# One transformer layer on one core: values' products, keys' distance products, the low-rank norms and the causal sums rearranged

### What is the reference?

```python
# 1. cross attention over 1601 keys, head width 32
q, k, v = heads(layernorm(x) @ WQ.T + bq), heads(ctx @ WK.T + bk), heads(ctx @ WV.T + bv)
scores = where(mask == 0, 1e-9, q @ k.T / sqrt(32))
x = x + merge(softmax(scores) @ v) @ WO.T + bo
# 2. self attention over 64 keys, with distances
scores = (q @ k.T + rel_q + rel_k) / sqrt(32)
#   rel_q[l, r] = q[l] . dist_emb[l - r + 511],  rel_k[l, r] = k[r] . dist_emb[l - r + 511]
x = x + layernorm(merge(softmax(scores) @ v) @ Wo + bo + hidden) * gamma + beta
# 3. f = layernorm(x);  h = rmsnorm(f, g1)   (both with eps 1e-5)
c = h @ w_down;  q, k, v = rope(c @ wq), rope(c @ wk), c @ wv      # width 256, head width 16
f = f + merge(softmax(causal(q @ k.T / 4)) @ v) @ w_up
x = x + f + experts(rmsnorm(f, g2))      # 8 experts, 2 a token
```

### What does the change do?

Four things are changed. (1) The values' products of a pair: before, three matmuls of 64 columns for each of 13 key tiles; after, the high half of the probabilities is multiplied with both halves of the values in one matmul of 128 columns, for all tiles, and then its low half with the high half of the values in 64 columns. The first group waits for the high transpose alone. The two results lie beside each other in PSUM: ScalarE scales the second into `out_low`, and VectorE, in a new step after the maxima, scales the first and adds it. (2) The padded keys `kp` are laid out so that the 64 columns that a key distance product reads are neighbours; they are written with a stride in return. (3) Layernorm and RMS norm of the low-rank stage share one variance; `g1` is multiplied into `w_down` by ScalarE. (4) The causal sums come from a column of ones behind each head's values.

```diff
@@ iteration / batch_steps (cross attention)
+    added = [("D", p - 2)] if read else []
+    return (read + [("S", p)] + low + [("M", p)] + added + list(jobs[:1]) + list(early) + list(jobs[1:2]) + [("E", p)]
...
@@ cross_attention, ScalarE outputs
-                    if p % NP == 0:
-                        act.wait_ge(out_free, a.b + 1)
+                    if n >= 2:
+                        act.wait_ge(o_read, 2 * (n - 1))
                     for h in range(2):
-                        nc.scalar.activation(
-                            out_b[...], ps_o[...],
-                            ACT.Copy, scale=rtotal[h * S:(h + 1) * S, p % 2:p % 2 + 1]).then_inc(o_read, 1)
+                        rows, at = slice(h * S, (h + 1) * S), p % 2 * 128 + 64 + h * DH
+                        nc.scalar.activation(out_low[rows, p % 2, :], ps_o[rows, at:at + DH], ACT.Copy,
+                                             scale=rtotal[rows, p % 2:p % 2 + 1]).then_inc(o_low, 1)
@@ cross_attention, VectorE, run at step "D"
+                def outputs(a, p):
+                    n = a.pair(p)
+                    if p % NP == 0:
+                        dve.wait_ge(out_free, a.b + 1)
+                    dve.wait_ge(o_low, 2 * (n + 1))
+                    for h in range(2):
+                        rows, at, col = slice(h * S, (h + 1) * S), p % 2 * 128 + h * DH, (2 * (p % NP) + h) * DH
+                        nc.vector.scalar_tensor_tensor(
+                            out=out_b[:, a.half(p), col:col + DH], in0=ps_o[rows, at:at + DH],
+                            scalar=rtotal[rows, p % 2:p % 2 + 1], in1=out_low[rows, p % 2, :], op0=ALU.mult,
+                            op1=ALU.add).then_inc(o_read, 1)
@@ cross_attention, TensorE outputs
-                    for part in range(2):
-                        pe.wait_ge(turned[part][k], 16 * (NP // 2 * a.b + p // 2 + 1))
...
+                    pe.wait_ge(turned[0][k], 16 * (NP // 2 * a.b + p // 2 + 1))
                     for kt in range(NKT):
                         m = tile_keys(kt)
-                        last = three(ps_o[:, k * 64:k * 64 + 64], lambda i: probT[0:m, k, i, kt, :],
-                                     lambda i: v[0:m, a.half(p), i, kt, h * 64:(h + 1) * 64], kt == 0, kt == NKT - 1)
+                        nc.tensor.matmul(ps_o[:, k * 128:(k + 1) * 128], probT[0:m, k, 0, kt, :],
+                                         v[0:m, a.half(p), :, kt, cols], start=(kt == 0), stop=False)
+                    pe.wait_ge(turned[1][k], 16 * (NP // 2 * a.b + p // 2 + 1))
+                    for kt in range(NKT):
+                        m = tile_keys(kt)
+                        last = nc.tensor.matmul(ps_o[:, k * 128:k * 128 + 64], probT[0:m, k, 1, kt, :],
+                                                v[0:m, a.half(p), 0, kt, cols], start=False, stop=(kt == NKT - 1))
@@ project_stage: key distances, and the two engines that write kp
-                                                    kp[:, i, :, :, r].rearrange("p b a -> p (b a)"),
+                                                    kp[:, i, r].rearrange("p b a -> p (b a)"),
...
-                            kp[:, 0, :, 2 * c + j, :], kT_s[...], ACT.Copy,
+                            kp[:, 0, :, :, 2 * c + j].rearrange("p s b -> p b s"), kT_s[...], ACT.Copy,
@@ causal attention: output products, VectorE sums and outputs
-                        ps[two * S:(two + 1) * S, 6 + t % 2, p * 2 * dk:(p + 1) * 2 * dk],
-                        probT[:, t, p, two * S:(two + 1) * S], vz[:, :, t, h * dk:(h + 1) * dk],
+                        ps[two * S:(two + 1) * S, 6 + t % 2, p * 2 * (dk + 1):(p + 1) * 2 * (dk + 1)],
+                        probT[:, t, p, two * S:(two + 1) * S], vz[:, :, t, h, :],
-            chain.link(nc.vector.reduce_sum(total[:, t, two, :], prob[:, t, :, two, :], AX.X))
-            chain.link(nc.vector.reciprocal(rtotal[:, t, two, :], total[:, t, two, :]))
...
+            for b in range(2):
+                chain.step(nc.vector.reciprocal(rtotal[:, t, b, :], o[:, :, b, dk]))
@@ low_rank_stage, TensorE
-                pe.wait_ge(w_in, 64)
+                pe.wait_ge(down_ready, NK)
@@ low_rank_stage, ScalarE
-                norm.scalar(nc, act)
-                rms.scalar(nc, act)
+                act.wait_ge(w_in, 64)
+                for k in range(NK):
+                    nc.scalar.activation(down[:, k, :], down[:, k, :], ACT.Copy,
+                                         scale=keep["bias"][:, B_G1 + k:B_G1 + k + 1]).then_inc(down_ready, 1)
+                act.wait_ge(std_ready, 2)
+                nc.scalar.activation(root[:], std[:], ACT.Sqrt).then_inc(root_ready, 1)
@@ low_rank_stage, VectorE
-                rms.vector(nc, dve, chain, f, 1e-5, about_zero=True)
...
+                nc.vector.tensor_scalar(std[:, 0], mom[:, :, 1], 1.0 + eps, eps * eps, ALU.mult, ALU.add).then_inc(std_ready, 1)
+                nc.vector.tensor_scalar_add(std[:, 1], mom[:, :, 1], eps).then_inc(std_ready, 1)
+                dve.wait_ge(root_ready, 1)
+                chain.link(nc.vector.reciprocal(rstd[:], root[:]))
+                for t in range(NT):
+                    nc.vector.tensor_scalar(g[:, t, :], x2[:, t, :], mom[:, t, 0:1], rstd[:, 0, t:t + 1],
+                                            ALU.subtract, ALU.mult).then_inc(g_ready, 1)
...
+                for t in range(NT):
+                    nc.vector.tensor_scalar(f[:, t, :], x2[:, t, :], mom[:, t, 0:1], rstd[:, 1, t:t + 1],
+                                            ALU.subtract, ALU.mult)
```

More of the change, by code:

```diff
@@ L233, in _ @@
                     last.then_inc(q_ps, 1)
-BQ, BK, BV, B2Q, B2K = 0, 4, 12, 16, 20
-B_ALL = 24
+BQ, BK, BV, B2Q, B2K, B_G1 = 0, 4, 12, 16, 20, 24
+B_ALL = 28
 def iteration(p, jobs, early=(), middle=(), start=False):
@@ L257, in iteration @@
     low, product = ([("L", p - 1)], [("PV", p - 1)]) if p >= 1 or not start else ([], [])
-    return (read + [("S", p)] + low + [("M", p)] + list(jobs[:1]) + list(early) + list(jobs[1:2]) + [("E", p)]
+    added = [("D", p - 2)] if read else []
+    return (read + [("S", p)] + low + [("M", p)] + added + list(jobs[:1]) + list(early) + list(jobs[1:2]) + [("E", p)]
             + list(middle) + list(jobs[2:3]) + [("H", p)] + list(jobs[3:]) + product)
@@ L282, in batch_steps @@
             out += iteration(p, keys_of(c, j, j + 1))
-        return out + iteration(6, []) + iteration(7, []) + [("O", NP - 2), ("L", NP - 1), ("PV", NP - 1), ("O", NP - 1)]
+        return out + iteration(6, []) + iteration(7, []) + [("O", NP - 2), ("D", NP - 2), ("L", NP - 1), ("PV", NP - 1), ("O", NP - 1), ("D", NP - 1)]
     out += iteration(2, keys_of(1, 0, 1) + keys_of(2, 0, 1))
@@ L366, in cross_attention @@
         out_b = sb("out_b", [S, 2, D])
+        out_low = sb("out_low", [P, 2, DH])
         biggest = sb("biggest", [P, 2])
@@ L380, in cross_attention @@
         job_done, job_hi, job_lo = map(sem, ("job_done", "job_hi", "job_lo"))
-        o_done, o_read, rtotal_ready, total_scaled, pads = map(
-            sem, ("o_done", "o_read", "rtotal_ready", "total_scaled", "pads"))
+        o_done, o_low, o_read, rtotal_ready, total_scaled, pads = map(
+            sem, ("o_done", "o_low", "o_read", "rtotal_ready", "total_scaled", "pads"))
         const, bias_k = keep["const"], keep["bias_k"]
@@ L536, in outputs @@
                     act.wait_ge(rtotal_ready, n + 1)
-                    if p % NP == 0:
-                        act.wait_ge(out_free, a.b + 1)
+                    if n >= 2:
+                        act.wait_ge(o_read, 2 * (n - 1))
                     for h in range(2):
-                        nc.scalar.activation(
-                            out_b[:, a.half(p), (2 * (p % NP) + h) * DH:(2 * (p % NP) + h + 1) * DH],
-                            ps_o[h * S:(h + 1) * S, (p % 2) * 64 + h * DH:(p % 2) * 64 + (h + 1) * DH],
-                            ACT.Copy, scale=rtotal[h * S:(h + 1) * S, p % 2:p % 2 + 1]).then_inc(o_read, 1)
+                        rows, at = slice(h * S, (h + 1) * S), p % 2 * 128 + 64 + h * DH
+                        nc.scalar.activation(out_low[rows, p % 2, :], ps_o[rows, at:at + DH], ACT.Copy,
+                                             scale=rtotal[rows, p % 2:p % 2 + 1]).then_inc(o_low, 1)
                 def body(a):
@@ L664, in body @@
                             maxima(a, s[1])
+                        elif s[0] == "D":
+                            outputs(a, s[1])
                         elif s[0] == "L":
@@ L710, in outputs @@
                         pe.wait_ge(job_lo, a.done(("V", NKT - 1)))
-                    for part in range(2):
-                        pe.wait_ge(turned[part][k], 16 * (NP // 2 * a.b + p // 2 + 1))
                     if not (a.first and p == 0):
                         pe.wait_ge(o_read, 2 * n)
+                    cols = slice(h * 64, (h + 1) * 64)
+                    pe.wait_ge(turned[0][k], 16 * (NP // 2 * a.b + p // 2 + 1))
```

(63 more changed lines are left out.)

### What does the profiler show before the change?

One profiled execution on the slowest core, in us unless ns is written; L12 is line 12 of the kernel. 1 busy time (PEld: TensorE's weight loads), 2 busy tenths in 40 slices (PEclk: granted clock), 3 DMA queues, 4 the chain that ended last, 5 costly groups with the idle time before them and its releaser, 6 DMA issues. The chain is left out here.

```text
span 1386.0 us, 26616 instructions
## 1 busy us (share of the span) xinstructions
PE 1196.5 (86%) x11338; PEld 762.7 (55%) x11338; DVE 898.9 (65%) x1365; ACT 833.2 (60%) x994; POOL 74.0 (5%) x41
## 2 busy tenths in 40 slices
PE   5898998998989989989898648977366799999995
PEld 2444554555555545545454324845244778888883
DVE  5446756666667557666575525355678899999982
ACT  3445866667667667676676614303044578888872
POOL 0000000000000000000000000021011101111110
PEclk9999999999999999999999869888687799999998
DMA  6327466576584665664854570610124599999982
GB/s 238 88 61 153 75 150 124 104 133 124 108 168 79 150 113 107 134 128 100 168 88 80 100 264 5 169 46 1 38 81 179 179 334 369 364 366 362 365 294 46
DMA packets 305845, 216.11 MB, mean 156 GB/s; under 512 B 238000, under 2 KB 264240, under 8 KB 305584
## 3 DMA queue, kind: packets, MB, share of 16 engines
q1 hardware_dynamic: 303424, 208.92, 57.2%
q0 software_dynamic: 2304, 5.51, 2.0%
HBM read 148.34 MB, written 12.58 MB: 116 GB/s over the span
## 5 line engine op out<-in xcount | busy, mean ns | idle before, releaser
L675 PE MATMUL x_ring<-wv_s,ctx_s 128*128 128x512 f16 (+1 forms) x1248 | 279.9, 381 | 0.0
L675 PE MATMUL x_ring<-ctx_s,wk_s 128*128 128x402 f16 x1536 | 270.6, 334 | 3.8 <-DVE ctx_s L124 2.3
L1623 DVE SCALAR_TENSOR_TENSOR e_w<-e_raw,e_w 128x2048 f16<-128x2048 f32 x90 | 204.2, 2286 | 27.7 <-ACT e_w L1619 27.7
L675 PEld LDWEIGHTS x_ring<-ctx_s,wk_s 128*128 128x128 f16 x1536 | 146.9, 98 | 125.0 <-issue 16.8
L675 PEld LDWEIGHTS x_ring<-wv_s,ctx_s 128*128 128x128 f16 (+1 forms) x1248 | 122.1, 99 | 148.4 <-issue 9.1
L1619 ACT ACTIVATE e_w<-e_raw 128x2048 f16<-128x2048 f32 x90 | 169.5, 1902 | 0.0
L1831 PE MATMUL e_ps<-e_outT,e_w 128*128 128x128 f16 x2880 | 165.6, 220 | 2.6 <-DVE e_w L1623 1.4
L1831 PEld LDWEIGHTS e_ps<-e_outT,e_w 128*128 128x128 f16 x2880 | 163.5, 99 | 3.3 <-DVE e_w L1623 1.6
L675 PE MATMUL x_ps_o<-x_v,x_probT 128*128 128x64 f16 (+1 forms) x2496 | 91.3, 199 | 63.0 <-issue 38.8
L582 DVE SCALAR_TENSOR_TENSOR x_v<-x_ring,x_v 128x512 f16<-128x512 f32 (+1 forms) x104 | 71.5, 688 | 101.0 <-ACT x_v L505 101.0
L675 PEld LDWEIGHTS x_ps_o<-x_v,x_probT 128*128 128x128 f16 (+1 forms) x2496 | 87.2, 102 | 82.2 <-issue 59.3
(11 more groups left out here) (257 smaller groups left out, 1305.2 us busy)
## 6 DMA issues: line engine op xcount, KB each, us to landing
e_raw<-in_w SPq DMA_DIRECT2D x90, 1024.0 KB, 7.4
ctx_raw<-in_ctxT SPq DMA_DIRECT2D x32, 804.0 KB, 5.8
x_mask_raw<-in_mask SPq DMA_DIRECT2D x16, 400.2 KB, 5.2
x_q_raw<-scratch_qT SPq DMA_DIRECT2D x32, 64.0 KB, 3.0
x_probT<-x_prob_s SPq DMA_TRANSPOSE x128, 4.0
scratch_q_rel<-p_x SPq DMA_DIRECT2D x8, 256.0 KB, 3.8
scratch_q_rel<-p_attnT SPq DMA_DIRECT2D x8, 256.0 KB, 3.9
q_rel<-scratch_q_rel SPq DMA_DIRECT2D x4, 512.0 KB, 6.9
```

What stands on the lines that cost most here:

```text
L675: last = nc.tensor.matmul(out, a(i), b(j), start=(start and n == 0), stop=(stop and n == 2))
L1623: self.nc.vector.scalar_tensor_tensor(out=self.part(n, 1), in0=self.raw[:, n % RAW], scalar=W_SCALE, in1=self.part(n, 0), op0=ALU.mult, op ...
```

### What were the times without the change?

| what | value |
|---|---|
| median of 3 runs | 1395.19 us |
| the profiled execution's own time | 1388.2 us |
| its span | 1386.0 us |
| TensorE, matmul / weight load busy | 1196.5 us (86%) / 762.7 us (55%) |
| VectorE busy | 898.9 us (65%) |
| ScalarE busy | 833.2 us (60%) |
| GpSimd busy | 74.0 us (5%) |
| granted TensorE clock, mean | 0.928 of full speed |

### What was expected?

Stages run one behind the other, so savings add; cross attention is bound by TensorE, with a few stalls a batch. Gains of 10 + 14.5 + 1.5 + 2.5 = 28.5 us gave 1366.5 us, range 1355 to 1380 us.

### What happened to the run time?

Change in run time: -1.8%.

The changed kernel takes 1369.61 us, the median of 4 runs (1368.36 to 1370.68), where the kernel before takes 1394.07 us on the same chip (1392.55 to 1396.2). The ratio is 0.9823, with a 95% interval from 0.9805 to 0.9841: 24.5 us less, or 1.8%. The profiled execution took 1370.17 us by its own time, with a span of 1368.4 us. The profiled execution of before was a favourable one (1388.2 us), so the two traces differ by only 17.6 us.

A forecast was written before the change was run, and what follows sets the result against it.

The forecast's parts named there:

- The key distances: Projection stage: 192 products of 64 columns go from 21.48 to about 6.4 us with neighbouring columns, 15 us less on TensorE's path.
- the skewed loads: Projection stage: issued until 899.5 us, they land about when the shortened stage ends and may take 1 us back.
- just keep up: Projection stage: ScalarE's and VectorE's copies, about 0.65 us a job by turns, were said to keep pace with TensorE.
- One product of 128 columns in place of two of 64 for the values: Cross attention: a key tile goes from 99 to 90 ns, saving 0.12 us a pair, 7.5 us for 64 pairs.
- The high group inside the wait for the low transpose: Cross attention: about 0.7 us of work runs inside TensorE's once-a-batch stall, saving 5 us over seven batches.
- VectorE's new step: Cross attention: two small instructions a pair cost 1 to 3 us where VectorE holds the chain.
- the 10 of the sum: Cross attention: net gain of 10 us from the values' products and the early high group, less VectorE's added instructions.
- The norms: Low-rank stage: 6 us of VectorE's work go, the root waits for four weights and scalings; gain 1.5 us.
- the causal sums: Causal stage: 0.68 us and a reciprocal for each of eight batches leave VectorE's chain; gain 2.5 us, part being kept.
- The strongest way to a slower end: Cross attention: the new step stalls TensorE half a microsecond in each of 64 iterations; 35 us more, 1402 us; slower 0.02.
- the layout's net: Projection stage: 14.5 us gained in the sum by reading the padded keys as neighbours.

### Why the prediction held in its time and missed in its terms

The prediction said 1366.5 us (1355 to 1380) and faster at 0.95; 1369.61 us were measured, 24.5 us less instead of 28.5. That is 1.8% (1.6 to 2.0). If only more than 2% counts as faster, the outcome is "same", which had been given 0.03; the prediction's own sum was 2.04%, so on that reading 0.95 was far too sure. The gain has two main causes. TensorE reads the columns of a key distance product as neighbours: the projection stage takes 109.7 us, and 116.4 us with the layout alone put back. And TensorE no longer stands idle with the high half of the probabilities ready: with that wait alone put back the kernel takes 7.0 us more. Two terms were far off in size, and the smaller ones less so.

- **The key distances, 21.48 us to 6.4 us on TensorE's own path: right.** They take about 6 us. With neighbouring reads and cheap writes the projection stage takes 102.2 us, and 116.4 us with strided reads: 14.2 us, of which 2.2 are the float32 projection of the values behind them, 13.98 instead of 16.2 us. That part was not foreseen: during the strided products the granted clock fell to 0.50 without a gap on TensorE, and the projection began at it; behind neighbouring reads it had the full one. A strided product of 64 columns, 128 bytes apart, starts (21.48 - 0.29)/191 = 111 ns after the one ahead of it, 0.29 us being the length of one; with neighbouring columns it is 29 ns. The Trainium skill, SBUF — State Buffer, section Door 1: The DMA port swizzle, says that each access that crosses to a new line of 16 bytes pays a penalty. The trace agrees with it.
- **What the layout costs on the writing side was left out; that is the step that failed.** Against the 15 us of the reads the prediction set only half a microsecond, for the skewed loads, and took the copies to "just keep up" as they had before. (The loads cost next to nothing: VectorE waits 0.40 us for them at the start of self attention, where it had waited 0.30 us for the barrier.) The diff moved the stride from the reader to two writers. ScalarE's eight writes of 128x512 take 4.88 us a pair instead of 1.33, VectorE's 2.52 instead of 0.62. ScalarE makes the keys' high halves between these writes, VectorE's low halves wait for them, and TensorE's query distances need the PSUM banks that those empty: TensorE waits 1.16 and 4.47 us, and behind the longer wait it runs at the lower clock. A kernel that writes the keys as neighbours and also reads neighbours, which pairs the columns wrongly and computes false distances but has the same instructions and waits, took 1362.51 us, 7.1 us less than the changed one, and the stage 7.6 us less. So the stage's net is 109.7 instead of 116.4 us, 6.6 and not 14.5 us, though with the layout alone put back the whole kernel took 1381.93 us, 9 us more by the ratios (3 to 15) and 12.3 by the medians; what lies beyond 6.6 us is open.
- **One product of 128 columns in place of two of 64 for the values, 0.12 us a pair and 7.5 us: wrong.** The term divided the 1.30 us of a timeline row of 39 products by 39, which makes 33 ns. Such a row ends when its last matmul has left the array, so the step from one start to the next is (1.30 - 0.19)/38 = 29 ns, with 0.19 us for one (its median in the tile's view), and (0.89 - 0.22)/12 = 56 ns for 128 columns. A key tile costs 3 x 29 = 87 ns before and 56 + 29 = 85 ns after. The pair went from 1.23 to 1.21 us, and the iterations that wait for nothing are shorter by the same 0.02 us: 1.3 us for 64 pairs, not 7.5. The Trainium skill, TensorE: Matmul & The Clock Gate, section Wait — 56ns, not 53.3ns?, gives 55.8 ns from start to start for 128 columns; the trace agrees.
- **The high group inside the wait for the low transpose, 5 us: right in mechanism, probably too small.** With one wait for both transposes and everything else kept, the ratio to before was 0.9873 (0.9845 to 0.9902) against 0.9823: 7.0 us, with 2 to 12 by the intervals. In the traces the two iterations around the stall take 26.3 to 27.1 us with one wait and 25.4 to 25.6 us with two, and in another iteration a shorter wait that came in most batches (means of 10.6 to 10.9 us instead of 10.5) is gone too: some 8 us over seven batches. The 0.7 us that the prediction counted are the work moved; moved ahead of the idle time it also runs at the full clock (0.89 us for the 13 products, behind the wait 1.55).
- **VectorE's new step, 1 to 3 us: right.** One iteration a batch takes 11.48 us instead of 11.08, in every trace with the step; there TensorE waits for VectorE's keys:

```profile
519.42 2.77 PE L690 MATMUL x_ring<-wv_s,ctx_s 128*128 128x512 f16 x12 [0.25 <-DVE qT L583]
```

  That is 7 x 0.4 = 2.8 us. The whole of cross attention, with the old products, the one wait and no new step, came to 1377.32 us: 7.0 us (3 to 11) and not the 10 of the sum.
- **The norms, 1.5 us, and the causal sums, 2.5 us:** the root waits for all four weights and four scalings, as said, and g is done 1.6 us earlier. The causal stage is 1.1 to 2.3 us shorter. By the stages the two are worth 2.4 to 3.9 us. With both put back together the kernel took 1369.62 us: nothing by the medians, 2.6 us by the ratios, with an interval from 3 us less to 8 us more. So 4 us were rather too many, but by how much is open.
- **The strongest way to a slower end did not come:** the new step did not stall each of the 64 iterations. TensorE waited for it in the last batch, 1.83, 4.81 and 4.46 us, but it had stalls of the same size there before (2.38, 2.15, 5.44 and 3.39 us), and the batch took 63.2 us instead of 63.7.

The parts put back one by one give 9.2 + 7.0 + 2.6 = 18.8 us by the ratios, or 20 by the medians. Some 5 of the 24.5 us belong to no single part. Each of the three has an interval of 4 to 6 us to either side, so this rest may be no more than noise. The whole run's granted clock was 0.921 to 0.927 in the timed runs of before and 0.933 to 0.936 in those of after, so a share may also come through the clock; it was not isolated. That the sum came close is in part luck: its terms were some 9 us too much (28.5 us against the 18.8 to 20 of the parts measured one by one), above all for the layout's net, 14.5 against the stage's 6.6, and for the values' products, 7.5 against 1.3. The whole came within 4 us only because of this rest, for which nothing was put down.

### What carries over to other kernels?

A new layout has a reader and a writer: price the stride on the side that gets it, and ask who waits for the instruction that comes after the slow one. A row of many pipelined matmuls is its first start to its last end; take the length of one off before dividing. An engine that waits for two transfers can often start on the first; that is worth the work moved, and the clock kept.

### What did the runs show of the hardware?

- Copies of 128x512 fp16 with an output stride of 128 bytes take about 2.44 us on ScalarE and 1.26 us on VectorE, against 0.66 and 0.31 us with neighbours (half of the pair's rows): a factor of 3.7 and 4. TensorE loses a factor of 3.8 on the same stride in its moving operand.
- Behind the waits of 3.55, 4.04 and 4.47 us looked at here, TensorE ran at a granted clock of 0.50, the lower of its two levels (1.2 GHz). Thirteen products of 128 columns take 0.89 us without such a wait ahead of them and 1.55 us behind one of 4.04 us.
- The granted clock also fell to 0.50 with no gap on TensorE, while it worked through products with strided columns (1.00 from 884 to 889 us, 0.50 from 894 to 905 us of the kernel before). These products took 111 ns from start to start at either clock; the float32 projection behind them took 16.2 us instead of 13.98.
- The same code took 61.1 to 65.4 us in the last batch of cross attention over four traces, and 327.3 to 330.8 us in the experts over eight. The seven batches ahead took 651.4 and 657.9 us in two traces of the kernel before. Differences of that size between two single traces say nothing.
